# Sixteen-way outermost dimensions in a conv/FFT/scan kernel's scratch transfers, image rows in pairs, and the gain set-up inside the first projection

## What was changed

- `proj_d` is laid out as [image, step of 8 rows, 2 rows, channel, 512 pixels], so that a projected tile is stored as 128 runs of 2 KB; its old store had 4 as the outermost dimension.
- The statistics' loads and the `ps_d` stores go over channels first (16 or 128 outermost) instead of over 8 groups of pixels; the matrices `block`, `wtile` and `wrep` are reordered to match. The statistics' second input comes in two transfers of 256 KB instead of one of 512 KB.
- The four transfers of enhanced channels for each group of stage E go over channels (16) before `j` (2).
- In the Fourier stage a partition holds rows 2p and 2p + 1 of an image, not rows p and p + 128, so that its loads and stores are runs of 2 KB; the weights of two of the four matmul steps are then read with a stride of 2.
- The gain chunks, their Tanh, the mixed weights and the end of the set-up are done between the steps of stage A of image 0, and the wait of all engines for them is gone. The small copy of one row through `rowb_d` is issued in the SP queue after half-step 39.

```diff
-        proj_d = scratch("proj_d", [B, 2 * CM, PIX])
+        proj_d = scratch("proj_d", [B, 32, 4, 2 * CM, 512])
...
-            pairs = [(fwd[:, :, :], t["fwd"].rearrange("(t p) n -> p t n", p=P)),
+            pairs = [(fwd[:, :, :], t["fwd"].rearrange("(p t) n -> p t n", t=2)),
...
-            for n in range(NSLOT // 16):
+
+            def load_basis(n):
                 if n >= 2:
                     sp.wait_ge(s["gain_ps"], n - 1)
                 sp.dma_start(basis[n % 2], t["basis"][:, 16 * n:16 * n + 16, :]).then_inc(s[f"basis_in{n % 2}"], 16)
+            load_basis(0)
+            load_basis(1)
...
+            def move_rowb():
+                sp.wait_ge(s["gain_t"], GCHUNKS)
+                sp.dma_start(rowb_d, extra[:, :, ROWB - 256], allow_slow_non_contiguous=True).then_inc(s["rowb_out"], 16)
+                sp.wait_ge(s["rowb_out"], 16)
+                sp.dma_start(yv(1024, P * CM)[0:1, :].rearrange("o (m l) -> o m l", l=P), rowb_d.rearrange("(o l) m -> o m l", o=1),
+                             allow_slow_non_contiguous=True).then_inc(s["rowb_in"], 16)
...
-                sp.dma_start(img[c % 4], proj_d[b, c, :].rearrange("(t p n) -> p t n", t=2, p=P)).then_inc(s[f"img_in{c % 4}"], 16)
+                sp.dma_start(img[c % 4], proj_d[b, :, :, c, :].rearrange("p k (t n) -> (p k) t n", t=2)).then_inc(s[f"img_in{c % 4}"], 16)
...
                     for a in range(64):
                         half_step(b, a)
+                        if a % 2 and 2 <= a // 2 + 2 < GCHUNKS:
+                            load_basis(a // 2 + 2)
+                        if a == 2 * GCHUNKS + 5:
+                            move_rowb()
...
-                        for dst, src in ((xe_t[it % 2], xe_d[b]), (xq_t[it % 2], proj_d[b, CM:2 * CM])):
-                            sp.dma_start(dst, src.rearrange("m (g n) -> g m n", g=8)[:, :, it * 1024:(it + 1) * 1024])\
-                              .then_inc(s[f"st_in{it % 2}"], 16)
+                        sp.dma_start(xe_t[it % 2], xe_d[b].rearrange("m (g n) -> (m g) n", g=8)[:, it * 1024:(it + 1) * 1024])\
+                          .then_inc(s[f"st_in{it % 2}"], 16)
+                        second = proj_d[b, :, :, CM:2 * CM, :].rearrange("(g q) k m n -> q k m g n", q=4)[it // 2]
+                        for j in range(2):
+                            sp.dma_start(xq_t[it % 2][:, j * 512:(j + 1) * 512], second[2 * (it % 2) + j]).then_inc(s[f"st_in{it % 2}"], 16)
...
-                        sp.dma_start(ps_d[b, i].rearrange("m (g n) -> g m n", g=8), part[src]).then_inc(s["ps_out"], 16)
+                        sp.dma_start(ps_d[b, i].rearrange("m (g n) -> (m g) n", g=8), part[src]).then_inc(s["ps_out"], 16)
...
-            pe.wait_ge(s["mv_setup"], 1)
...
-                            last = mm(bank[:, 6, tx * SIDE:(tx + 1) * SIDE], img[c % 4][:, ty, tx * P:(tx + 1) * P], fwd[:, ty, :],
+                            last = mm(bank[:, 6, tx * SIDE:(tx + 1) * SIDE], img[c % 4][:, ty, tx::2], fwd[:, ty, :],
...
-                            last = mm(bank[:, 7, ty * SIDE:(ty + 1) * SIDE], half2[c % 2][:, tl, ty * P:(ty + 1) * P], inv[:, tl, :],
+                            last = mm(bank[:, 7, ty * SIDE:(ty + 1) * SIDE], half2[c % 2][:, tl, ty::2], inv[:, tl, :],
...
                 if kind == "A":
                     for p in range(32):
+                        if p < GCHUNKS:
+                            gain_chunk(p)
+                        if p == GCHUNKS:
+                            mix_weights()
                         project(b, p)
...
-                act.dma_start(proj_d[b, :, p * 2048:(p + 1) * 2048].rearrange("m (k n) -> k m n", k=4), pstage[q]).then_inc(s[f"proj_out{q}"], 16)
+                act.dma_start(proj_d[b, p].rearrange("k m n -> (k m) n"), pstage[q]).then_inc(s[f"proj_out{q}"], 16)
...
-                    act.dma_start(xe_d[b, c, :].rearrange("(t p n) -> p t n", t=2, p=P),
+                    act.dma_start(xe_d[b, c, :].rearrange("(p t n) -> p t n", t=2, p=P),
                                   xe_s[c % 2].rearrange("p (t n) -> p t n", t=2)).then_inc(s[f"xe_out{c % 2}"], 16)
...
-                        px = xe_d[b, :, g * 4096:(g + 1) * 4096].rearrange("m (j k n) -> k j m n", j=2, k=4)
+                        px = xe_d[b, :, g * 4096:(g + 1) * 4096].rearrange("m (j k n) -> k m j n", j=2, k=4)
                         for r in range(4):
                             act.dma_start(xe_c[g % 2][32 * r:32 * r + 32, :], px[r]).then_inc(s[f"xe_in{g % 2}"], 16)
...
-            dve.drain().then_inc(s["mv_setup"], 1)
...
+                        if a == 2 * GCHUNKS + 8:
+                            finish_setup()
```

More of the change, by code:

```diff
@@ L117, in columns @@
     for j in range(2):
-        c[:, 16 + j] = part % 2 == j
+        c[:, 16 + j] = np.arange(P) % 2 == j
     c[:, 18] = 0.5
@@ L134 @@
 SLOTS = 6
+GCHUNKS = NSLOT // 16
 ROWSTEPS, STEPS = 36, 71
@@ L242, in build @@
         extra = yv(7200, 256).rearrange("p (m k) -> p m k", m=CM)
+        wt6 = yv(7456, 192).rearrange("p (t n) -> p t n", t=2)
         rawpool = yv(3328, 512).rearrange("p (t n) -> p t n", t=2)
@@ L294, in of_lines @@
             return a.rearrange("p (r w) -> p w r", w=4) if col else rows4(a)
-        names = """consts_in basis_in0 basis_in1 gain_ps gain_t rowb_out rowb_in ve_setup te_setup mv_setup phase
+        names = """consts_in basis_in0 basis_in1 gain_ps gain_t rowb_out rowb_in ve_setup te_setup phase
         x_in0 x_in1 x_in2 x_in3 x_in4 x_in5 x_out0 x_out1 x_out2 x_out3 x_out4 x_out5
@@ L353, in _ @@
                      (yv(256, 256), t["wrep"]), (yv(512, 128), t["block"]), (yv(640, 128), t["ident"]),
-                     (yv(768, 16)[0:GK, :], t["wgain"])]
+                     (yv(768, 16)[0:GK, :], t["wgain"]), (wt6, t["wtile6"].rearrange("(t p) n -> p t n", p=P))]
             for dst, src in pairs:
                 sp.dma_start(dst, src).then_inc(s["consts_in"], 16)
-            for n in range(NSLOT // 16):
+            def load_basis(n):
                 if n >= 2:
@@ L513, in _, with gain_chunk @@
             mm = nc.tensor.matmul
-            pe.wait_ge(s["consts_in"], 16 * 13)
+            pe.wait_ge(s["consts_in"], 16 * 14)
             pe.wait_ge(s["ve_setup"], 5)
-            for n in range(NSLOT // 16):
+            def gain_chunk(n):
                 q = n % 2
@@ L524, in _, with mix_weights @@
                 last.then_inc(s["gain_ps"], 1)
[L525 to L537, removed]
-            pe.wait_ge(s["mv_setup"], 1)
+            def mix_weights():
+                pe.wait_ge(s["ve_setup"], 8)
+                wt = [yv(h * P, P) for h in range(2)]
+                for o in range(2):
+                    for v, col in ((gnw, 0), (gnb, 2)):
+                        for h in range(2):
+                            mm(bank[:, 2, col + o:col + o + 1], rawpool[:, h, o * P:(o + 1) * P], v[:, h:h + 1], start=h == 0, stop=h == 1)
+                for h in range(2):
+                    mm(bank[:, 3, 0:1], wt[h], ones[:, 0:1], start=h == 0, stop=h == 1)
+                for h in range(2):
+                    mm(bank[:, 4, 0:P], wt[h], wt[h], start=h == 0, stop=h == 1)
+                for h in range(2):
+                    last = mm(bank[0:6 * CM, 5, 0:SIDE], wt6[:, h, :], wpool[:, h, :], start=h == 0, stop=h == 1)
+                last.then_inc(s["te_setup"], 1)
             def project(b, p):
@@ L603, in _ @@
                         q = it % 2
-                        pe.wait_ge(s[f"st_in{q}"], 32 * (4 * b + it // 2 + 1))
+                        pe.wait_ge(s[f"st_in{q}"], 48 * (4 * b + it // 2 + 1))
                         if it >= 2:
@@ L703, in _, with tanh_chunk @@
             A = nc.scalar.activation
-            for n in range(NSLOT // 16):
-                q = n % 2
+            def tanh_chunk(n):
                 act.wait_ge(s["gain_ps"], n + 1)
                 dst = gains[:, :, 16 * n:16 * n + 16] if n < 16 else extra
-                A(dst, bank[:, q, 0:16 * CM].rearrange("p (k m) -> p m k", m=CM), ACT.Tanh).then_inc(s["gain_t"], 1)
-            act.wait_ge(s["mv_setup"], 1)
+                A(dst, bank[:, n % 2, 0:16 * CM].rearrange("p (k m) -> p m k", m=CM), ACT.Tanh).then_inc(s["gain_t"], 1)
             def square(b, a):
@@ L785, in _ @@
                     for a in range(64):
+                        if a % 2 == 0 and a // 2 < GCHUNKS:
+                            tanh_chunk(a // 2)
                         half_step(b, a)
@@ L938, in _ @@
             su = Steps(dve, "ve_setup")
-            dve.wait_ge(s["consts_in"], 16 * 13)
+            dve.wait_ge(s["consts_in"], 16 * 14)
             w32, r1 = yv(768, 16)[0:GK, :], yv(816, 16)[0:GK, :]
@@ L959, in _ @@
                 ts(wxe[:, j, :], yv(256, 256), cols[:, 16 + j:17 + j], None, ALU.mult)
[L961 to L988, removed]
-            dve.drain().then_inc(s["mv_setup"], 1)
+            def finish_setup():
+                dve.wait_ge(s["te_setup"], 1)
```

(35 more changed lines are left out.)

## The computation

```python
# layer 0
xp = einsum('bchw,mc->bmhw', x, w_in)                  # 256 -> 16 channels
fs = fft2(xp)
gain = 1 + 0.5 * tanh(einsum('ahw,cahw->chw', aw, weights[:, :, ridx]))   # high frequencies only
x_enh = ifft2((abs(fs) + 1e-8) * gain * exp(1j * angle(fs))).real
x = x + einsum('bmhw,cm->bchw', x_enh, w_out)          # 16 -> 256 channels
# layer 1
y = (x - mean(x)) * rsqrt(var(x) + 1e-5) * gn_w + gn_b # mean and variance of a whole image
y = mean over 2 x 2 pixels                             # 128 x 128
y = einsum('oc,bchw->bohw', w_in1, y); y, gate = y[:, :128], y[:, 128:]
y = silu(depthwise_conv3x3(y, w_dw))
rows, cols = bidirectional scans of y along rows and along columns, each
             s = (1 - d) * s + d * v,  d = sigmoid(wd y + bd), v = wv y + bv
y = 0.5 * (rows + cols) * sigmoid(gate)
out = x + bilinear_resize(einsum('oc,bchw->bohw', w_out1, y))
```

## The kernel as it stood

| | us |
|---|---|
| time, median of 3 runs | 4839.96 |
| lowest and highest | 4839.52 to 4848.91 |
| profiled execution, own time | 4843.75 |
| its span in the profile | 4841.9 |
| TensorE busy | 3802.2 (79%) |
| VectorE busy | 3324.7 (69%) |
| ScalarE busy | 1750.5 (36%) |
| moved by DMA | 1308.72 MB, mean 270 GB/s |

### Its profile

How to read it: one execution, slowest core, us unless ns; L and a number is a source line. 1 busy time by engine, 2 the same in 40 slices (tenths; PEclk the granted TensorE clock), 3 DMA queues, 4 the chain that set the end, 5 groups by cost and what they waited for, 6 DMA issues and landing times.

```text
span 4841.9 us, 39775 instructions
## 1 busy us (share of the span) xinstructions
PE 3802.2 (79%) x12644; PEld 1643.9 (34%) x12644; DVE 3324.7 (69%) x4760; ACT 1750.5 (36%) x2430; POOL 400.0 (8%) x428
## 2 busy tenths in 40 slices
PE   3346649987889749987889848988798949997887
PEld 2004413322444313332444413333344413432222
DVE  2344439987767638987767746989677726897665
ACT  1453227775111027776111025778011104571000
POOL 0000000001211000000212000000211100002221
PEclk9668879998999879998999978999899979998888
DMA  5883378887989868878888867878888853357888
GB/s 170 320 321 115 90 247 275 267 284 274 334 319 339 304 222 298 281 275 279 325 316 320 335 210 277 288 251 313 296 319 329 328 181 108 111 203 280 334 340 334
DMA packets 361453, 1308.72 MB, mean 270 GB/s; under 512 B 36646, under 2 KB 71462, under 8 KB 295710
## 3 DMA queue, kind: packets, MB, share of 16 engines
q1 hardware_dynamic: 226078, 869.92, 52.4%
q10 hardware_dynamic: 135168, 436.26, 23.9%
HBM read 840.47 MB, written 465.58 MB: 270 GB/s over the span
## 4 chain that ended last, share of the span: by engine, by line
PE 51%; DMA 14%; DVE 10%; issue 8%; ACT 5%; ACTq 1%; POOL 1%; SPq 0%; DVEq 0%; POOLq 0%
PE bank L692 11%; PE bank L660 9%; PE bank L623 7%; DMA Y<-proj_d 5%; DMA Z<-gate_d 5%; PE bank L695 4%; PE bank L641 4%; PE bank L644 3%; DVE ring L1266 3%; PE bank L547 3%; PE bank L579 2%; PE bank L587 2%; PE bank L569 2%; DMA Z<-pool_d 2%; PE bank L560 2%
## 5 line engine op out<-in xcount | busy, mean ns | idle before, releaser
L692 PE MATMUL bank<-Z,wup 128*128 128x512 f32 x2048 | 998.8, 630 | 153.1 <-DVE ring L1266 63.4
L1266 DVE TENSOR_TENSOR ring<-ring,bank 128x1024 f32<-128x1024 f32 x512 | 601.6, 1216 | 402.7 <-PE bank L695 391.2
L623 PE MATMUL bank<-Z,wpool 128*128 128x512 f32 x1024 | 506.5, 618 | 155.0 <-issue 104.3
L692 PEld LDWEIGHTS bank<-Z,wup 128*128 128x128 f32 x2048 | 399.6, 201 | 648.2 <-issue 500.4
L714 ACT ACTIVATE Z<-ring 128x2048 bf16<-128x2048 f32 x256 | 487.8, 1905 | 208.7 <-ACT Z L721 79.2
L547 PE MATMUL bank<-ring,wproj 128*32 128x512 f32 x2048 | 307.2, 727 | 222.1 <-DMA ring<-in_x 162.8
L996 DVE TENSOR_TENSOR Z<-ring 128x1024 f32<-128x1024 f32 x256 | 312.3, 1220 | 241.8 <-DMA ring<-in_x 239.6
L660 PE MATMUL bank<-Y,taps 128*128 128x512 f32 x1040 | 473.4, 597 | 4.3 <-ACT Y L837 4.3
L918 POOL TENSOR_TENSOR Y<-Y,Z 128x512 f32<-128x512 f32 x128 | 162.1, 1266 | 3132.2 <-DMA Z<-gate_d 3132.2
L623 PEld LDWEIGHTS bank<-Z,wpool 128*128 128x128 f32 x1024 | 196.1, 196 | 459.2 <-issue 378.8
L641 PE MATMUL bank<-Y,wscan 128*128 128x512 f32 x512 | 306.9, 681 | 19.4 <-ACT Y L834 19.4
(11 more groups left out here) (163 smaller groups left out, 4429.8 us busy)
## 6 DMA issues: line engine op xcount, KB each, us to landing
ring<-in_x SPq DMA_DIRECT2D x512, 1024.0 KB, 8.7
out<-ring ACTq DMA_DIRECT2D x256, 1024.0 KB, 10.8
Z<-pool_d SPq DMA_DIRECT2D x256, 512.0 KB, 5.1
pool_d<-Z SPq DMA_DIRECT2D x128, 512.0 KB, 4.4
proj_d<-Z ACTq DMA_DIRECT2D x128, 256.0 KB
sum_d<-Z SPq DMA_DIRECT2D x128, 256.0 KB, 4.9
gate_d<-Z ACTq DMA_DIRECT2D x128, 256.0 KB, 4.7
Z<-sum_d ACTq DMA_DIRECT2D x128, 256.0 KB, 5.5
```

Of the source, the lines that this page charges most:

```text
L623: mm(dst, wpool[:, h, o * P:(o + 1) * P], pl[j % 2][:, h, :], start=h == 0, stop=False)
L692: mm(bank[:, 2 * pair[e] + m, :], wup[:, h * P:(h + 1) * P], up[p % 2][:, a:a + 512], start=True, stop=False)
L1266: tt(xv, xv, bank[:, 2 * pair:2 * pair + 2, :].rearrange("p k n -> p (k n)"), ALU.add).then_inc(s["added"], 1)
```

## A guess before measuring

It took four places to be bound by transfers or waits for them: 58 (start) + 128 (statistics' loads) + 36 (parts) + 45 (stages E and layers) = 267 us, shaded to 255, giving 4585 us, range 4490 to 4680.

## Measured

The edit saved 7.4% of the run time.

The kernel after takes 4483.72 us (median of 4 runs, 4478.81 to 4494.33) against 4839.74 us before (4 runs): a ratio of 0.9265, 95% interval 0.9243 to 0.9286, or 356 us less. The profiled execution has a span of 4484.7 us. 4585 us had been predicted, with 4490 to 4680 as the range.

What follows compares the result with a forecast made beforehand.

Steps and rivals of the forecast that it cites:

- Set-up and stage A: Start of the kernel: set-up done between stage A's steps ends the stage near 330 us instead of 395; 58 us off.
- The copy of one gain row: Start of the kernel: this copy holds the SP queue for some 23 us, partly hidden by loads under way.
- Statistics and parts: Stage D: wider-spread loads save 32 us per image, 128 for four; the wait for stored parts 9 each, 36 in all.
- the layer: Layers with image b + 1 inside: perhaps 4 us less each.
- Last stage E: Stage E of the last image: enhanced channels over 16 engines instead of 2 lift the DMA share, 15 us less.
- The other stages E: The three other stages E: the same spread saves 6 us in each, TensorE being nearly full as well.
- The strongest way to a slower kernel: Fourier pieces: stride-2 weights double their load time, queue ordering gives the gains back; about 4900 us; slower 0.04.
- Shading and range: Whole kernel: the 267 us sum shaded to 255, as ring loads may take the freed room; range 4490 to 4680 us.

## Looking back

### Why the prediction had the direction and missed the size

The main cause of the 356 us is that many transfers of 64 to 512 KB ran on 2, 4 or 8 of the 16 DMA engines, because their outermost dimension was 2, 4 or 8, and that the stages around them were as slow as their fullest engine. Put back one group at a time in the kernel after, the loads of enhanced channels (2 engines) cost 93 us, the statistics' loads and the stores of the parts (8) 125 us, and the stores of the projected tiles (4) 88.5 us: 307 us together. The number of engines shows in the count of small packets: with the enhanced loads put back it falls by 3583, and 256 loads on 2 engines instead of 16 give 256 x 14 = 3584. Putting the set-up back ahead of stage A cost 14.5 us, and the ranges of the two kernels overlap. The remaining 35 us are not placed: the groups share engines and each was undone alone, and the new order of image rows, with its runs of 2 KB, was not undone at all.

- **Set-up and stage A: about the right size by luck, for the wrong reason.** It was said that hiding the set-up would take 58 us off. 74 us went. But most of them come from the stores of projected tiles, 8.4 MB that had gone through four engines: with these put back, the Fourier stage starts at 383.4 us instead of 323.5, 60 us later. With the set-up put back, it starts at 331.0 us, only 7.5 us later, and this kernel, with its set-up where it was before, still starts its Fourier stage 67 us earlier than the kernel before. The failed step is to take the DMA rate of the old stage A, 310 GB/s at a share of 0.85, as near its best (310 to 340 GB/s were put in for the whole stretch). Spread evenly, stage A runs at 405 GB/s. Since it is then bound by DMA alone, work hidden in it only pays if the DMA engines keep moving data at that rate, and they did not: 347 GB/s beside the gain chunks, although the DMA share was 1.02 there (why is not shown), and a stop around 220 us.
- **The copy of one gain row.** It was expected to hold the SP queue for some 23 us, partly hidden. It was not hidden: made contiguous, the kernel was 21 us faster and the Fourier stage started 22 us earlier.
- **Statistics and parts: size right.** 164 us were forecast for four images, 128 for the loads and 36 for the wait for the parts. Measured from the first load to the end of that wait, four images lost 171 us (516 to 345). The loads on the chain lost 149 us (255 to 106) and the wait 46 (104 to 58), so both terms were somewhat low, and other steps of the chain took some 24 us back. The whole of stage D lost 187 us, so 16 went in the layer, where 12 were forecast. The mechanism was right but not whole: undoing these transfers alone gives back 124 us of stage D, and undoing the projected tiles alone, of which this term said nothing, 37; 25 us of the stage are not placed.
- **Last stage E: the largest miss.** 15 us were forecast, 65 measured. Two steps failed. The first is the ceiling: 331 GB/s at a DMA share of 0.87 was scaled to "370 GB/s would be all engines busy". The division gives 380, and the kernel after holds 408 GB/s there. The second is the part of it that was taken: 455 us x 331 / 370 is 407 us, 48 us off even by that ceiling, and 15 were taken with no working. A mean share over 16 engines hides that two of them are the limit. The sum that works goes by the fullest engine. At full rate, 405 GB/s / 16 = 25.3 GB/s for each. 151 MB over sixteen are 9.4 MB each; 4.2 MB more over two make 11.5 MB on these, 456 us; over sixteen 9.7 MB, 383 us. Measured: 455.3 us before, 454.3 with the old loads put back, 390.1 after. The same sum for stage A, 5.8 or 7.3 MB on the fullest engine, gives 62 us; 67 were measured with the set-up ahead in both kernels, and 60 with the stores alone put back, of which some 24 came through a longer wait for one small copy. Both sums take it that small transfers use the same engines each time; the trace does not name engines, so that stays inferred from the times. That the bytes on the fullest engines cost the time, and not the late landing of the enhanced loads, is likewise inferred: the sum agrees, and `gate_d` lands later in the faster stage (17.1 against 13.5 us), but no run has four engines and the old number of loads.
- **The other stages E: 18 us forecast, 31 measured**, 17 of them by the enhanced loads, both against a sum that varies by some 18 us among kernels with the same stage E. TensorE is busy about 435 of 504 us there, so little was to be had.
- **The strongest way to a slower kernel,** strided weights in the Fourier pieces, did not happen. The load was feared to take twice as long; the strided loads take 209 and 196 ns where they took 204 and 189, and the Fourier stage of image 0 stands at 164 us in both traces.
- **Shading and range.** 12 us were taken off because the ring might use up the freed room, and the range ended at 4490. The terms of the start and of both kinds of stage E were sized too low, 79 us together, with the same mistaken ceiling behind them, so the errors added up instead of cancelling.

The Trainium skill, "DMA: Bandwidth & Descriptors", section "Where 436 GB/s comes from", says that for transfers between HBM and SBUF the HBM side binds at about 358 GB/s for each core; its section "Bandwidth" ties this figure to both cores of an HBM domain streaming. The 405 to 414 GB/s of stage A and the 408 GB/s of the last stage E, with one core at work, are above it, so it is no bound for this kernel.

### What to carry to other kernels

Before any sum of bytes over bandwidth, look at the outermost dimension of each transfer, on both sides: if it is 2, 4 or 8, as in this kernel, put its bytes on so many engines only, and take the stage's time from the fullest engine. A mean DMA share of 0.85 to 0.9 through a stage can be such an imbalance and need not be near the end of what there is; here it hid up to 30% (310 against 405 GB/s). Stretches of a few us show it: with the enhanced loads on two engines the rate swung between 217 and 437 GB/s, where the mean was 330. Once a stage is bound by DMA, work moved into it is worth only as much as the engines would otherwise have lost, and a copy in 4-byte pieces, though of 8 KB, can hold up loads of 1 MB.

### What the runs showed of the hardware

- 4.2 MB of 155 MB (under 3%) on two engines made the last stage E 64 us, or 16%, longer than the same bytes on sixteen (454.3 against 390.1 us).
- Two copies of 8 KB in pieces of 4 B took 18.8 and 13.1 us, and during them the sixteen engines together moved 3 to 28 GB/s in the slowest stretches of 5 us, although loads of 1 MB had been issued to the queue 10 us before the second one ended:

```profile
221.33 0.61 SPq L395 DMA_DIRECT2D Y<-rowb_d  x1
222.05 1.42 SPq L383 DMA_DIRECT2D ring<-in_x  x1
...
224.09 1.51 SPq L383 DMA_DIRECT2D ring<-in_x  x2
```

- The issue of one DMA of enhanced channels takes 613 ns of ScalarE's queue. Four times as many transfers of a quarter of the size, with the same bytes, made the kernel 241 us slower; here such a split cost more than the even spread had given (93 us).
- TensorE in stage A stands at the lower of its two clocks most of the time (a granted clock of 0.61 to 0.69 in the mean, where the lower one is 0.50), and little hangs on it there: in the last 72 us it is busy for 32 us while the DMA engines are full.
